# Products of a constant table that nobody reads, in TensorE's queue around two attentions and the experts

## The chip, the cores and the metric

One Trainium2 chip, all 8 NeuronCores. Every core runs the same program on its own inputs; the cores don't exchange data. The metric is device time in microseconds of the slowest core, as a median of several executions. Engines: TensorE (PE) multiplies, its weight loads are shown apart (PEld), VectorE (DVE), ScalarE (ACT), GpSimd (POOL), and SyncE (SP), which issues DMAs. PEclk is the granted share of TensorE's full clock.

## The reference

A two-layer block on 2048 tokens of width 128, fp32. Each layer adds an attention and a feed-forward part to its input, both fed from the same normalised tokens. What matters here:

```python
x = L0_attn_x                                  # (1, 2048, 128)
xn = layernorm(x)
x = x + softmax_attention0(xn) + ternary_ffn(xn)      # 16 heads of 8, causal, over all 2048 tokens
xn = layernorm(x)
x = x + linear_attention(xn) + block(xn)
# block: h = x + softmax_attention1(rmsnorm(x)); y = h + moe(rmsnorm(h))
# moe: 8 experts, hidden 384, top 2 by router softmax; silu(x wg) * (x wu) @ wd
```

## The kernel before

Layer 0 is computed in full on every core. In layer 1 each core computes keys and values of all tokens, but its own 256 of the 2048 queries (every eighth token), and its own tokens through the experts. So the first softmax attention ("a0") is the long part, 16 jobs (4 query chunks of 512 by 4 groups of 4 heads), and the second one ("a1") has 4 jobs.

**An attention.** A softmax needs each query's maximum first. For that TensorE makes scores with queries on the partitions (line 799, with a causal mask added by line 809), in units of two PSUM banks, and DVE reduces them (line 996). There are two slots for units, so TensorE may fill one while DVE reduces the other; `pe.wait_ge(unit_used, u - 1)` is the wait for a slot. Queries and keys are split into bf16 parts whose products are summed over 48 rows; the two banks of a unit come from the two halves of the array's rows. When a job's maxima are complete, they are transposed (a "turn" unit, line 815) and sent by DMA into rows 48 and 49 beside the queries. Then come the scores with keys on the partitions (line 857, 50 rows, three PSUM banks in a ring), ScalarE's exponential (line 928), GpSimd's clearing of the triangle at diagonal tiles (line 960), and the product with the values (line 879: `probs` by 9 columns, four heads in four column groups, fp32). At a job's end ScalarE copies the context (line 949), and TensorE and DVE divide, transpose and project it (lines 820, 825 and 842: units "norm", "flip" and "proj").

**What else is in the queue.** The ternary feed-forward network's products (line 890 up, line 896 down; `hidden` between them through ScalarE and GpSimd) fill the first attention: before its first scores, and again in its end. While the first maxima are being made, DVE also splits keys and queries of later chunks into bf16 parts (lines 271, 343 and 275), which SP's queue writes to DRAM and reads back in the layout that TensorE needs.

**The order.** A planner (`Plan`) fixes one order of events for every engine ahead of time, from estimated costs and due times; each engine walks through `events` in that order, with semaphores between them. `events` holds units, scores, products and network products. The jobs go by query chunk 3, 2, 1, 0, so the last four jobs have one chunk of keys, all four of its tiles diagonal, with widths of 512, 384, 256 and 128 queries.

**The experts** are a block of their own after the second attention: a normalisation over own tokens (DVE line 1666 on, GpSimd), transposes (line 1578), the router (line 1583), then per expert 6 gate and up products (line 1603) and 6 down products (line 1592).

`rows64` is a constant bf16 table of 128 by 256 (two identity-like halves), loaded at the start and used as weights of the mask products.

Of the kernel before, what the change touches and what calls it, by code (L numbers as in the profile page):

```python
# [13 lines left out]
P = 128  # L14
# [393 lines left out]
class Clock:  # L408
# [12 lines left out]
    def idle(self):  # L421
        return max(self.issue, *self.half)
# [35 lines left out]
class Plan:  # L458
# [17 lines left out]
    def merge(self):  # L476
# [105 lines left out]
        while s < len(groups) * SB or m < len(groups) or first or special or others or network:  # L582
# [53 lines left out]
            else:  # L636
# [19 lines left out]
               for prs in (((0, 1),) if kc == cq and 2 * P * (i + 1) <= CH else ((0,), (1,)))] for cq in range(NC)],  # L656
# [3 lines left out]
             network=[unit for n in ORDER  # L660
                      for unit in (*[("up", n, g) for g in range(F0 // P)], *[("down", n, i) for i in range(TC)])])
# [7 lines left out]


def attention(nc, core, ps, tag, plan, c, qs, ks, values, masks, wo, base, out, q_staged, k_staged, probs, probs_free=(),
              more_loads=None, scalar_loads=None, before=None, base_ready=None, network=None, others=None, aside=None, between=None):

# [8 lines left out]
    jobs, units, groups, events = plan.jobs, plan.units, plan.groups, plan.events  # L684
# [72 lines left out]
    with nc.Block() as block:  # L757
# [20 lines left out]
        def _(pe):  # L778
# [4 lines left out]
            def unit(u):  # L783
# [4 lines left out]
                if kind == "max":  # L788
# [5 lines left out]
                    if kc not in k_here:  # L794
                        pe.wait_ge(*k_staged[kc])
                        k_here.add(kc)
                    for m, pr in enumerate(prs):
                        for half in range(2):
                            ins = pe.matmul(ps[:, bank + half, m * w:(m + 1) * w],  # L799
                                            qs[rows(half, False), cq, 2 * j + pr, i * P:(i + 1) * P],  # L800
                                            ks[rows(half, False), 2 * j + pr, kc * CH:kc * CH + w],
                                            start=(m == 0), stop=masked is None, skip_group_check=True)
# [36 lines left out]
                else:  # L839
                    pe.wait_ge(unit_used, plan.flip[n] + 1)  # L840
                    for i in range(TQ):
                        ins = pe.matmul(ps[:, bank, i * P:(i + 1) * P], ctx_cols[:, n % 2, i * P:(i + 1) * P], wo[:],
                                        start=True, stop=True)
                ins.then_inc(unit_made, 1)

            def scores(k, s):
                n, (t, skip, masked) = groups[k]
# [36 lines left out]
            def network_product(b):  # L884
# [12 lines left out]
                                        start=(g == 0), stop=(g == G - 1))  # L897
                ins.then_inc(scored, 1)

            for kind, n in events:  # L900
                if kind == "unit":
                    unit(n)
                elif kind == "scores":
                    scores(n // SB, n % SB)
                elif kind == "network":
                    network_product(n)
                elif kind == "product":
                    product(n)

        @block.scalar  # L910
        def _(act):
# [628 lines left out]
            (xn_ready, norms.made(0, NC)))  # L1540


def experts(nc, core, ps, ident, powers, weights, weights_in, small_in, hid, acc, w_router, g2, order, out):

    U = E * HC
    G = 4
# [20 lines left out]
    with nc.Block() as block:  # L1567
        @block.sync
        def _(sp):
            sp.wait_ge(added, E * OT)  # L1570
            sp.dma_start(out.rearrange("(o p) d -> p o d", p=P), acc[:]).then_inc(stored, 16)
            sp.wait_ge(stored, 16)

        @block.tensor
        def _(pe):
            pe.wait_ge(tok_ready, OT)
            for o in range(OT):
                ins = pe.transpose(ps[:, 7, o * P:(o + 1) * P], normed[:, o, :], ident[:])  # L1578
# [119 lines left out]
def build(nc, a, out):  # L1698
    with ExitStack() as outer:
# [28 lines left out]
        with ExitStack() as ctx0:  # L1728
# [28 lines left out]
            def next_layer_loads(sp):  # L1757
# [4 lines left out]
            attention(nc, w0, ps, "a0", EVERY, c, qs, ks, values,  # L1762
                      (lambda these, part, i, kc, w: c["future"][these, part], None),
                      wo, x, x, full(q_staged[0]), full(k_staged[0]), probs, parts_stored, next_layer_loads, before=front, base_ready=(biased, 1),
                      network=(cols, fcT, projT, hidden, tern, m1, uT, gate, tern_made), aside=norms.early(),
                      between={7 * (i + 1): split for i, split in enumerate(late)})


        with ExitStack() as ctx1:
# [19 lines left out]
            with ExitStack() as early:  # L1789
# [20 lines left out]
                           lambda these, part, heads: late_rows[these, part].rearrange("p (h q) -> p h q", h=heads)),  # L1810
                          wo, norms.xn_own, hid_own, full(q_staged[1]), full(k_staged[1]), probs1, more_loads=router_loads,
                          scalar_loads=expert_loads, before=front, base_ready=own_there,
                          others=linear_units)
            experts(nc, w1, ps, ident, c["powers"], (gates, ups, downs[:]), (experts_in, 48), (small_in, 48), hid_own, x_own,
                    w_router, g2, order, out)


# [70 lines left out]
```

## Time and profile before

| | before |
|---|---|
| median of 3 runs | 689.01 us (687.56 to 697.8) |
| the profiled execution | 687.06 us |
| its slowest core's span | 685.2 us |
| spans of all cores | 672.0 to 685.2 us |
| mean granted clock of the cores | 0.900 to 0.924 |
| PE / DVE / ACT busy, slowest core | 596.9 (87%) / 506.6 (74%) / 403.0 us (59%) |

Busy is the union of an engine's instruction times. A matmul's end is modelled, so a busy TensorE may still be issuing slowly. A clock of 0.5 is 1.2 GHz and a clock of 1.0 is 2.4 GHz; a mean between them is a mixture of stretches at either.

### The profile page before, as it was taken

The numbers are of one execution on the slowest core, as the hardware profiler recorded it, in microseconds if no ns is written. First come the engines' busy times: TensorE is split into PE (matmuls) and PEld (weight loads), VectorE is DVE, ScalarE is ACT, GpSimd is POOL, SyncE is SP. The second block draws the span as 40 slices with busy tenths as digits, with TensorE's granted clock in tenths as the row PEclk, the third lists the DMA queues.
The fourth block names the chain that finished last, engine by engine and source line by source line (L and its number), as shares of the span: only waits on it lengthen the run. The fifth ranks groups of instructions, "written<-read, shape, count | busy, mean of one in ns | idle before, by whom it ended". The sixth has DMA issues, their size and how long they took to land. (4 is left out here: it accounts for less than half of the span.)

```text
span 685.2 us, 12665 instructions; the slowest of 8 cores (672.0 to 685.2 us)
## 1 busy us (share of the span) xinstructions
PE 596.9 (87%) x4978; PEld 260.6 (38%) x4978; DVE 506.6 (74%) x780; ACT 403.0 (59%) x911; POOL 122.3 (18%) x167
## 2 busy tenths in 40 slices
PE   4679889999999999999999999989775249999698
PEld 1424432323222333232333344424644004456497
DVE  5778799899999988988888888551485267991254
ACT  3512158788877877888887787554135004665342
POOL 3764220101010011010011112243553000000000
PEclk9968799999999999999999999956998556999699
DMA  5995700000000000000000000000559950000000
GB/s 134 263 238 119 148 1 1 2 1 1 1 2 1 1 1 2 1 2 2 2 1 1 2 3 2 2 1 0 174 115 226 273 128 2 2 4 2 1 1 9
DMA packets 35540, 32.11 MB, mean 47 GB/s; under 512 B 7156, under 2 KB 33924, under 8 KB 35220
## 3 DMA queue, kind: packets, MB, share of 16 engines
q1 hardware_dynamic: 31560, 26.05, 15.8%
q10 hardware_dynamic: 3920, 5.24, 2.6%
q8 instruction: 40, 0.66, 0.4%
q14 instruction: 20, 0.16, 0.1%
HBM read 21.17 MB, written 9.96 MB: 45 GB/s over the span
## 5 line engine op out<-in xcount | busy, mean ns | idle before, releaser
L996 DVE TENSOR_REDUCE a_part_max<-psum 128x2 f32<-128x1024 f32 (+3 forms) x336 | 379.2, 1170 | 60.7 <-PE psum L809 36.6
L928 ACT ACTIVATE a_probs<-psum 128x512 f32<-128x512 f32 (+8 forms) x768 | 335.1, 521 | 137.2 <-PE psum L857 73.9
L879 PE MATMUL psum<-a_probs,values 128*9 128x512 f32 (+15 forms) x1792 | 180.9, 479 | 2.1 <-POOL a_probs L960 1.7
L857 PE MATMUL psum<-qs,ks 50*128 50x512 bf16 (+3 forms) x640 | 166.6, 362 | 6.4 <-ACT a_probs L928 3.8
L799 PE MATMUL psum<-ks,qs 48*128 48x512 bf16 (+3 forms) x640 | 135.8, 359 | 10.6 <-DVE a_part_max L996 6.4
L857 PEld LDWEIGHTS psum<-qs,ks 50*128 50x128 bf16 x640 | 45.8, 94 | 159.3 <-ACT a_probs L928 139.3
L960 POOL TENSOR_SCALAR_AFFINE_SELECT a_probs<-a_probs 128x512 f32<-128x512 f32 x64 | 40.8, 638 | 330.1 <-ACT a_probs L928 329.7
L799 PEld LDWEIGHTS psum<-ks,qs 48*128 48x128 bf16 x640 | 35.6, 94 | 52.7 <-DVE a_part_max L996 32.4
L879 PEld LDWEIGHTS psum<-a_probs,values 128*9 128x9 f32 x1792 | 27.4, 89 | 56.6 <-issue 40.5
L799 PE MATMUL psum<-ks,qs_own 48*128 48x512 bf16 x96 | 24.2, 472 | 27.8 <-issue 15.6
L809 PE MATMUL psum<-future,rows 64*128 64x128 bf16 (+2 forms) x384 | 36.2, 218 | 0.0
L1025 DVE RECIPROCAL a_rden<-psum 128x16 f32<-128x16 f32 (+1 forms) x20 | 4.9, 247 | 37.2 <-PE psum L820 37.1
L809 PEld LDWEIGHTS psum<-future,rows 64*128 64x128 bf16 x384 | 25.6, 96 | 8.3 <-issue 0.5
L938 ACT ACTIVATE hidden<-psum 128x512 f32<-128x512 f32 x16 | 9.6, 597 | 29.6 <-PE psum L890 29.6
L857 PE MATMUL psum<-qs_own,ks 50*128 50x256 bf16 (+15 forms) x256 | 25.7, 235 | 0.0
L820 PEld LDWEIGHTS psum<-ident,a_ctx_rows 128*128 128x128 f32 x144 | 19.7, 210 | 12.4 <-DVE a_part_max L996 8.0
L820 PE MATMUL psum<-ident,a_ctx_rows 128*128 128x36 f32 x144 | 21.7, 298 | 1.4 <-ACT a_ctx_rows L949 1.1
L890 PE MATMUL psum<-cols,fcT 128*128 128x512 f32 x32 | 22.6, 796 | 0.0
L943 ACT COPY a_down_out<-psum 128x128 f32<-128x128 f32 x16 | 4.2, 265 | 30.1 <-PE psum L896 30.1
L896 PE MATMUL psum<-projT,hidden 128*128 128x128 f32 x128 | 21.0, 319 | 1.0 <-DVE x L1049 0.8
L1622 ACT ACTIVATE moe_silu<-psum 128x256 f32<-128x256 f32 x24 | 9.0, 383 | 20.1 <-PE psum L1603 14.3
L1627 POOL TENSOR_SCALAR n_var<-n_var 128x2 f32<-128x2 f32 x1 | 0.2, 219 | 115.0 <-DVE n_var L1672 115.0
(206 smaller groups left out, 561.9 us busy)
## 6 DMA issues: line engine op xcount, KB each, us to landing
ks<-parts SPq DMA_DIRECT2D x16, 384.0 KB, 8.1
parts<-a_probs SPq DMA_DIRECT2D x8, 384.0 KB, 3.1
qs<-parts SPq DMA_DIRECT2D x8, 384.0 KB, 6.1
parts<-a_probs SPq DMA_DIRECT2D x8, 256.0 KB, 3.6
gates<-in_tables SPq DMA_DIRECT2D x1, 2048.0 KB, 9.7
parts<-parts SPq DMA_DIRECT2D x4, 384.0 KB, 5.5
gates<-in_wg ACTq DMA_DIRECT2D x1, 1536.0 KB, 12.5
ups<-in_wu ACTq DMA_DIRECT2D x1, 1536.0 KB, 18.5
```

Source lines behind the costliest of these rows:

```text
L799: ins = pe.matmul(ps[:, bank + half, m * w:(m + 1) * w], qs[rows(half, False), cq, 2 * j + pr, i * P:(i + 1) * P], ks[rows(half, False), 2 ...
L809: ins = pe.matmul(ps[:, bank + half, 0:len(prs) * w].rearrange("p (m w) -> p m w", w=w)[:, :, masked + after:], c["rows64"][these, part], ...
L820: ins = pe.matmul(ps[:, bank, i * HR:(i + 1) * HR], ctx_rows[:, n % 2, i * P:(i + 1) * P], heads_of_rows, start=True, stop=True)
L857: ins = pe.matmul(bank[:, m, skip:W], ks[rows(half, True), 2 * j + pr, t * P:(t + 1) * P], qs[rows(half, True), cq, 2 * j + pr, skip:W], s ...
L879: ins = pe.matmul(ps[32 * g:32 * g + D + 1, O0, skip:W], values[:, t, HQ * j + g, :], probs[:, k % RING, g % 2, g // 2, skip:W], start=(t ...
L890: ins = pe.matmul(ps[:, bank_of(b), :], fcT[:, what * P:(what + 1) * P], cols[:, n * CH:(n + 1) * CH], start=True, stop=True)
L896: ins = pe.matmul(ps[:, bank_of(b), 0:P], relu[:, g, what * P:(what + 1) * P], projT[:, g, :], start=(g == 0), stop=(g == G - 1))
L928: act.activation(probs[:, k % RING, half, prs[0]:prs[-1] + 1, skip:W], ps[:, bank_of(b), :].rearrange("p (h q) -> p h q", h=HB)[:, :, skip:W],
L938: act.activation(relu[:, g, :], ps[:, bank_of(e), :], ACT.Relu).then_inc(exped, 1)
L960: pool.affine_select(out=corner, in_=corner, compare_op=ALU.is_ge, fill=0.0, base=0, pattern=[[0, 2], [0, 2], [1, masked]], channel_multip ...
L996: dve.tensor_reduce(part_max[live, b, :, kc].rearrange("p (h m i) -> p h m i", h=2, m=2)[:, :, prs[0]:prs[-1] + 1, i], ps[live, bank:bank ...
L1622: act.activation(silu[:, u % G, :], ps[:, u % G, 0:OWN], ACT.Silu).then_inc(silued, 1)
```

## The change

A helper `idle(bank, count)` issues products of `rows64` with itself, 128x128 weights by 256 columns, into a PSUM bank that the next real product overwrites, or that holds nothing. No engine waits for them or reads them. Their places:

- in both attentions, for each unit of maxima ahead of the first scores (`early_idle`): three before an unmasked unit, one before a masked one, behind the unit's waits;
- in the first attention (`late_idle`), from the second unit after the last turn unit on: two after every scores and every product event;
- at the start of the experts' block: 36, ahead of the wait for the normed tokens.

```diff
+                    if early_idle and u < first_scored:
+                        idle(bank, 1 if masked is not None else 3)
                     for m, pr in enumerate(prs):
                         for half in range(2):
                             ins = pe.matmul(ps[:, bank + half, m * w:(m + 1) * w],
...
+            def idle(bank, count):
+                tile = c["rows64"][:].rearrange("p a b -> p (a b)")
+                for _ in range(count):
+                    pe.matmul(ps[:, bank, 0:2 * P], tile[:, 0:P], tile, start=True, stop=True, skip_group_check=True)
...
+            first_scored = events[next(i for i, (kind, _) in enumerate(events) if kind == "scores") - 1][1]
+            maxima_over = False
             for kind, n in events:
                 if kind == "unit":
                     unit(n)
+                    maxima_over = late_idle and n >= plan.turn[len(jobs) - 1] + 2
...
+                if maxima_over and kind in ("scores", "product"):
+                    idle(1, 2)
...
+            tile = idle[:].rearrange("p a b -> p (a b)")
+            for _ in range(36):
+                pe.matmul(ps[:, 0, 0:2 * P], tile[:, 0:P], tile, start=True, stop=True, skip_group_check=True)
             pe.wait_ge(tok_ready, OT)
...
-                      network=(cols, fcT, projT, hidden, tern, m1, uT, gate, tern_made), aside=norms.early(),
+                      early_idle=True, late_idle=True, network=(cols, fcT, projT, hidden, tern, m1, uT, gate, tern_made), aside=norms.early(),
...
-                          others=linear_units)
-            experts(nc, w1, ps, ident, c["powers"], (gates, ups, downs[:]), (experts_in, 48), (small_in, 48), hid_own, x_own,
+                          others=linear_units, early_idle=True)
+            experts(nc, w1, ps, c["rows64"], ident, c["powers"], (gates, ups, downs[:]), (experts_in, 48), (small_in, 48), hid_own, x_own,
```

TensorE's queue has 274 products more: 81, 134, 23 and 36 at the four places. The lines of the file move with the change: 799 becomes 801, 857 becomes 865, 879 becomes 887, 890 becomes 898. The queues of the other engines stay as they were.

TensorE, first maxima of the first attention, where unmasked units begin beside up products of the network. Before:

```order
L829 MATMUL psum<-ident,tern 128x128 x4
L830 MATMUL psum<-uT,m 128x512
L799 MATMUL psum<-ks,qs 128x512 x4
L890 MATMUL psum<-cols,fcT 128x512
L799 MATMUL psum<-ks,qs 128x512 x2
L890 MATMUL psum<-cols,fcT 128x512
L799 MATMUL psum<-ks,qs 128x512 x2
```

With the change:

```order
L831 MATMUL psum<-ident,tern 128x128 x4
L832 MATMUL psum<-uT,m 128x512
L852 MATMUL psum<-rows 128x256 x3
L801 MATMUL psum<-ks,qs 128x512 x2
L852 MATMUL psum<-rows 128x256 x3
L801 MATMUL psum<-ks,qs 128x512 x2
L898 MATMUL psum<-cols,fcT 128x512
L852 MATMUL psum<-rows 128x256 x3
L801 MATMUL psum<-ks,qs 128x512 x2
```

Three added products (the rows named `rows`) now stand ahead of each pair for a maximum, between the network product and it.

TensorE, end of the first attention: one stretch of scores (`qs,ks`) and products with values. Before:

```order
L857 MATMUL psum<-qs,ks 128x256
L879 MATMUL psum<-a_probs,values 9x512 x4
L857 MATMUL psum<-qs,ks 128x256 x3
L879 MATMUL psum<-a_probs,values 9x384 x4
L857 MATMUL psum<-qs,ks 128x128 x4
L857 MATMUL psum<-qs,ks 128x512 x2
L879 MATMUL psum<-a_probs,values 9x256 x4
```

With the change:

```order
L865 MATMUL psum<-qs,ks 128x256
L852 MATMUL psum<-rows 128x256 x2
L887 MATMUL psum<-a_probs,values 9x512 x4
L852 MATMUL psum<-rows 128x256 x2
L865 MATMUL psum<-qs,ks 128x256
L852 MATMUL psum<-rows 128x256 x2
L865 MATMUL psum<-qs,ks 128x256
L852 MATMUL psum<-rows 128x256 x2
L865 MATMUL psum<-qs,ks 128x256
L852 MATMUL psum<-rows 128x256 x2
L887 MATMUL psum<-a_probs,values 9x384 x4
```

Where scores followed each other directly, each now has two added products behind it, and the product with the values too.

TensorE, from the second attention's last projection into the experts. Before:

```order
L825 MATMUL psum<-ident,a_ctx_tok 128x128 x2
L842 MATMUL psum<-wo,a_ctx_cols 128x128 x2
L757 UNCONDITIONAL_BRANCH
L1574 UNCONDITIONAL_BRANCH
L1578 MATMUL psum<-ident,moe_normed 128x128 x2
L1583 MATMUL psum<-w_router,moe_cols 128x8 x2
```

With the change:

```order
L827 MATMUL psum<-ident,a_ctx_tok 128x128 x2
L844 MATMUL psum<-wo,a_ctx_cols 128x128 x2
L757 UNCONDITIONAL_BRANCH
L1587 UNCONDITIONAL_BRANCH
L1591 MATMUL psum<-rows 128x256 x36
L1594 MATMUL psum<-ident,moe_normed 128x128 x2
L1599 MATMUL psum<-w_router,moe_cols 128x8 x2
```

The 36 stand between the change of blocks and the transposes of the normed tokens.

## Rows read from the trace of the kernel before

**Rows 1.** the cores: span and mean granted clock
```profile
core 2: 676.6 us, clock 0.919
core 6: 685.2 us, clock 0.900
```

**Rows 2.** the page, part 2: granted TensorE clock in tenths, 40 slices of the span
```profile
PEclk9968799999999999999999999956998556999699
```

**Rows 3.** windows of core 6: stretch and length, busy us by engine, PEclk, DMA
```profile
35.30:93.30 58.00, 48.01 (x223) 22.99 (x223) 46.53 (x50) 9.55 (x21) 27.00 (x27) 0.76 0.66 143
35.30:55.10 19.80, 16.80 (x64) 5.61 (x65) 14.92 (x16) 1.79 (x3) 12.71 (x9) 0.57 0.92 200
432.20:484.30 52.10, 47.82 (x302) 20.34 (x297) 17.52 (x81) 26.61 (x72) 18.75 (x28) 0.71 0.01 1
444.60:470.70 26.10, 23.31 (x132) 7.06 (x128) 9.91 (x48) 14.41 (x40) 9.45 (x16) 0.50 0.00 1
558.60:577.00 18.40, 14.92 (x103) 5.26 (x105) 15.13 (x17) 4.72 (x10) 0.00 (x0) 0.50 0.00 1
647.10:652.20 5.10, 4.55 (x13) 3.64 (x14) 2.40 (x15) 0.76 (x2) 0.00 (x0) 0.50 0.01 2
652.20:685.20 33.00, 30.14 (x186) 27.61 (x185) 15.32 (x44) 11.38 (x26) 0.00 (x0) 1.00 0.02 5
```

**Rows 4.** windows of core 2: first maxima, and the end of the first attention
```profile
38.70:92.50 53.80, 44.33 (x223) 21.06 (x223) 46.66 (x50) 9.55 (x21) 25.47 (x25) 0.82 0.65 153
431.60:477.80 46.20, 41.40 (x302) 18.98 (x297) 17.50 (x81) 26.49 (x73) 18.75 (x28) 0.85 0.01 2
```

**Rows 5.** timeline of core 6, TensorE, first maxima: start, length, what, idle before
```profile
47.84 0.61 PE L799 MATMUL psum<-ks,qs 48*128 48x512 bf16 x2
50.38 0.61 PE L799 MATMUL psum<-ks,qs 48*128 48x512 bf16 x2
64.59 0.39 PE L799 MATMUL psum<-ks,qs 48*128 48x512 bf16 x2
65.97 0.39 PE L799 MATMUL psum<-ks,qs 48*128 48x512 bf16 x2
72.81 0.61 PE L799 MATMUL psum<-ks,qs 48*128 48x512 bf16 x2 [3.36 <-DVE a_part_max L996]
```

**Rows 6.** timeline of core 6, DVE, first maxima
```profile
60.53 7.10 DVE L996 TENSOR_REDUCE a_part_max<-psum 128x2 f32<-128x1024 f32 x6
```

**Rows 7.** timeline of core 6, TensorE, end of the first attention
```profile
451.42 0.61 PE L879 MATMUL psum<-a_probs,values 128*9 128x128 f32 x8 [1.72 <-POOL a_probs L960]
458.83 0.39 PE L857 MATMUL psum<-qs,ks 50*128 50x128 bf16 x3
469.75 0.39 PE L857 MATMUL psum<-qs,ks 50*128 50x128 bf16 x3
```

**Rows 8.** core 4, the same place: timeline of TensorE
```profile
457.60 0.28 PE L857 MATMUL psum<-qs,ks 50*128 50x128 bf16 x3
465.13 0.30 PE L857 MATMUL psum<-qs,ks 50*128 50x128 bf16 x3
```

**Rows 9.** window of core 4: one job at full clock
```profile
457.60:465.10 7.50, 6.62 (x60) 2.52 (x56) 0.55 (x2) 6.23 (x17) 2.51 (x4) 1.00 0.00 0
```

**Rows 10.** groups of TensorE's instructions by form: busy us, mean ns
```profile
L799 PE MATMUL psum<-ks,qs 48*128 48x512 bf16 x448 | 108.7, 396 | 7.6 <-DVE a_part_max L996 5.0 <-DVE fcT L1036 1.0 <-DVE projT L1039 0.5
L809 PE MATMUL psum<-future,rows 64*128 64x128 bf16 x192 | 30.7, 219 | 0.0
L809 PE MATMUL psum<-future,rows 64*128 64x256 bf16 x64 | 11.6, 270 | 0.0
```

**Rows 11.** timeline of core 6, TensorE, second attention: keys land
```profile
558.64 1.03 PE L799 MATMUL psum<-ks,qs_own 48*128 48x512 bf16 x4 [7.20 <-DMA ks<-parts]
```

**Rows 12.** timeline of core 6, TensorE: the experts' first product
```profile
647.08 0.69 PE L1578 MATMUL psum<-ident,moe_normed 128*128 128x128 f32 x2 [4.42 <-DVE moe_normed L1676]
```

**Rows 13.** timeline of core 6, DVE: the experts' first instruction
```profile
643.66 0.49 DVE L1666 BATCH_NORM_STATS2 n_st<-hid_own 128x6 f32<-128x128 f32 x2 [0.53 <-PEq L757]
```

More of the change, by code:

```diff
@@ L671, in attention @@
 def attention(nc, core, ps, tag, plan, c, qs, ks, values, masks, wo, base, out, q_staged, k_staged, probs, probs_free=(),
-              more_loads=None, scalar_loads=None, before=None, base_ready=None, network=None, others=None, aside=None, between=None):
+              more_loads=None, scalar_loads=None, before=None, base_ready=None, network=None, others=None, aside=None, between=None, early_idle=False, late_idle=False):
     W, TQ, HB, SB = plan.W, plan.TQ, plan.HB, plan.SB
@@ L1540, in layer1_front, with experts @@
             (xn_ready, norms.made(0, NC)))
-def experts(nc, core, ps, ident, powers, weights, weights_in, small_in, hid, acc, w_router, g2, order, out):
+def experts(nc, core, ps, idle, ident, powers, weights, weights_in, small_in, hid, acc, w_router, g2, order, out):
     U = E * HC
```

## The prediction, made before the changed kernel ran

> **What bounds the kernel now.** The spans of the cores come first: the slowest core sets the time, and core 6 (685.2 us) ends 8.6 us behind core 2 (676.6 us) on the same program, at a lower mean clock, 0.900 against 0.919 [rows 1]. The clock line of the page says where [rows 2]: near full speed through the middle, with dips at slices 3 to 5, 27 and 28, 31 to 34 and 38. Those are the four places that the change touches. The windows put numbers on them, for core 6 [rows 3] and core 2 [rows 4]. Over the 58.0 us of first maxima in the first attention the mean granted clock is 0.76, so (1 - 0.76) / 0.5 x 58.0 = 27.8 us ran at the lower level (1.2 GHz instead of 2.4); on core 2 it is 19.4 us of 53.8. The first attention's end lasts 52.1 us on core 6 and 46.2 on core 2, with 30 and 14 us at the lower level; that difference is most of the 8.6 us. TensorE was busy 23.3 of 26.1 us there at 0.50, so it was not idle when it ran slowly. The second attention's first maxima ran wholly at 0.50 (18.4 us from the landing of the keys on), and so did the start of the experts (5.1 us).
>
> In the first maxima the unit to watch is one pair of products for a maximum with one network product behind it, from one L799 row to the next: 2.54 us at the lower level (47.84 to 50.38), 1.38 at the upper (64.59 to 65.97) [rows 5]. DVE's reductions run back to back at 7.10 / 6 = 1.18 us [rows 6]. So TensorE is the later of the two at either level, by little at the upper one. In the end of the first attention the unit is a job: four key tiles of falling width, with 16 score events and 4 products. From one job's 128-column scores to the next job's it takes 10.92 us at half clock on core 6 [rows 7] and 7.53 at full clock on core 4 [rows 8].
>
> **What one added product costs.** It is 128 rows by 128 columns of weights in bf16, with 256 columns moving. No such product is in the trace. Of the nearest, 256 columns take 270 ns and 128 take 219 [rows 10], so 128 more columns cost 51 ns and 256 cost 0.10 us of TensorE's stream at the upper level, the level at which nearly all of them ran; at half clock twice that, 0.20. The real product's waits for its PSUM slot, for queries and for keys stand ahead of the added ones in TensorE's queue: these are not in the wait but behind it, and push the real product back. They are covered only where DVE still works 1.18 us on the other slot and TensorE has nothing else to do.
>
> **First maxima, first attention.** 33 units: 9 with a mask get one product each, 24 get three, 81 in all. Three cost 0.31 us at the upper level and 0.61 at the lower. Some 20 of the 24 have a network product beside them and lie on TensorE's path: 20 x 0.31 = 6.2 us at most; short waits absorb a little, and I take 5. The wait of 3.36 us before 72.81 [rows 5], behind bf16 splits on DVE, stays, since DVE sets it. The other side is the clock. Core 6 did eight such cycles at the lower level: four before 55.1, at 0.57 [rows 3], and four from 72.81, whose L799 pair takes 0.61 us like the slow ones [rows 5]. That is 8 x (2.54 - 1.38) = 9.3 us, if none stays. The start has few added products (one per masked unit, none at the weights' transposes), so I give back half, 4.7, and 0.8 at the transposes: net -0.5 on core 6. The bounds are -6 (all given back, half of the cost hidden) and +10 (5 + 8 x 0.61, nothing given back). Core 2 with fewer slow cycles gets 2 back: +3.
>
> **End of the first attention.** From the second unit after the last turned maximum on (near 440 us) two products follow every score event and every product: 134, 40 to a job, so 3.35 jobs. At full clock 40 x 0.102 = 4.1 us are added to a job. Two products on the two halves of the array's rows overlap now: a pair of 512 columns takes 0.39 us [rows 5], and one of them has a mean of 0.396 [rows 10]. An added product uses all 128 rows and stands between the scores, so pairs come apart: 16 scores average 320 columns, 8 x 0.13 = 1.0 us at most; I take 0.6. Hidden is what TensorE idles now, 7.5 - 6.6 = 0.9 us [rows 9], and 0.5 more between products: 7.53 + 4.1 + 0.6 - 1.4 = 10.8 us. ScalarE, 6.2 us per job [rows 9], has room. So a job at full clock with the added work takes what a job at half clock takes without it. Core 6: 3.35 x -0.1 = -0.3; part of the 1.72 us wait for GpSimd's clearing is filled [rows 7], -1.0; and its 4.6 us at full clock before 444.6 grow by 3.3 / 7.53, +2.0: net +0.7. Core 2, mostly at full clock: 3.35 x 3.3 = 11.1, less 14 us of half clock given back at (10.92 - 7.53) / 10.92 = 0.31 each, 4.3, less 1.7: +5.1. The bounds for core 6 are -9 (clock full, added products free) and +27 (clock low: 3.35 x 40 x 0.20).
> The Trainium skill, TensorE: Matmul & The Clock Gate, Part 3 (The mechanism), has it that products on different row groups run at once, which the rows bear out (0.39 us for two); by it an added full-height product costs more than its own columns wherever it parts such a pair. Counting every pair as lost would add 0.4 us to a job.
>
> **Second attention's first maxima.** 15 units get 23. TensorE waits for keys until 558.64 [rows 11]; then three added products stand between their landing and the product that DVE waits for: 3 x 0.20 = +0.6. Later units have some room beside 1.18 us on DVE. If the clock rises, up to 3 of the 18.4 us come back; but the added products end where scores begin, and it may fall again. I take +0.5, bounds -3 and +2.
>
> **Experts.** 36 are issued at the block's start, ahead of the wait for normed tokens. TensorE idled 4.42 us before 647.08 [rows 12]; DVE's first instruction of the block is at 643.66 [rows 13], so some 3.5 us are open. The 36 take 3.7 us at full clock and 7.3 at half, and they begin at half. If the level rises under way it is some 5.9, so the transposes and all behind them are 2.4 us late. In return the 5.1 us at 0.50 [rows 3] run at full clock, -2.5. Net 0, bounds -2.5 and +3.8.
>
> **Sum.** Core 6: 685.2 - 0.5 + 0.7 + 0.5 + 0 = 685.9. Core 2: 676.6 + 3 + 5.1 + 0.5 + 0 = 685.2. The cores come together, and the slowest barely moves: +0.7 us on a profiled execution of 687.06 us (1.9 over its span). The median of the runs shown is 689.01; with +0.7, rounded up, **690 us**.
>
> **The rivals.** (1) Faster: the added products fall into waits after all, and the clock stays up at all four places. Core 6: -9.3 - 9 - 3 - 2.5 = -24, to 661; core 2, with less to win: -3.5 - 4.3 - 3 - 2.5 = -13, to 663. The slowest core is then near 664, the time 668 us. For it: the dense stretch from 652.2 keeps 1.00 [rows 3]. Against it: where the products stand in the queue. Chance 0.14. (2) Slower: the clock stays at half in the end of the first attention although products are added. Each costs 0.20 then: +27, and +5 at the first maxima: 721 us. It decides from 4.1 us per job over now on (13.8 us in all). For it: that stretch was 89% busy at 0.50 [rows 3], so being busy was no help. Against it: full-height products near the end ran at 1.00. Chance 0.10. (3) Something between holds the cores: the second softmax's keys come by DMA, and TensorE sat 7.20 us for them [rows 11]. If that landing does not follow TensorE, gains and losses ahead of it vanish: 689 us. Chance 0.12. (4) More activity on eight cores lowers the level granted in the middle. Over the 339 us from 93.3 to 432.2 a level of 0.95 would already cost 17 us, so this ends above 706. Windows of dense work show 1.00. Chance 0.02.
> The Trainium skill, TensorE: Matmul & The Clock Gate, Part 1 (Seeing it yourself), speaks against the change here: dense products on three or more cores of a die bring the clock down to 13/16. An estimate from that page for the middle is 339 x 3/13 = +78 us. This case's dense stretch from 652.2, with all cores at the same work, was granted 1.00, so the trace does not agree.
>
> **How the numbers follow.** The forecast has 0.62. A measurement of this kernel can tell about 2%, 13.8 us, from no change. Below 675: most of rival 1, 0.13. Above 703: rivals 2 and 4, less their mild forms, 0.11. Within: 0.76. For 8 in 10 the range goes 13 us down, half-way into rival 1, and 12 up, for a job at 14 us: 677 to 702.
>
> **What would show it.** Right: core spans within some 6 us of each other; mean clocks above 0.93; a job in the end of the first attention near 11 us at clock 1.00; the cycle at the first maxima at 1.70 us; the experts' last added product ending after the tokens are ready. Wrong: a job of 8 to 9 us (added products covered), one near 19 (clock low), or spans further apart than before.

## The result, and the profile after

The changed kernel took 703.38 us (median of four executions; 701.98 to 704.03 apart from one disturbed execution at 736.86, which is left out of the ratio), against 688.28 us of the kernel before. The ratio is 1.0234, with an interval of 1.0196 to 1.0272: slower, by some 15 us and outside the range of the prediction, while the interval leaves open whether by more than 2%. The profiled execution took 702.74 us.

The cores after (core, span, mean granted clock), which answer to [rows 1]:

```profile
core 1: 701.0 us, clock 0.937
core 2: 690.6 us, clock 0.940
core 6: 700.1 us, clock 0.937
```

The granted clock in 40 slices, core 1, which answers to [rows 2]:

```profile
PEclk9969999999999999999999999999989656999899
```

The clock rose, on core 6 from 0.900 to 0.937, and the kernel still got slower. The dips at slices 27 and 28 are gone; those of the first maxima, of the second attention and of the experts' start are still there. A better clock is no gain by itself.

The same stages as in [rows 3], core 6 (stretch and length, busy us by engine as in [rows 3], granted clock, DMA): first maxima, end of the first attention, first maxima of the second attention from the keys' landing, experts from the first gates on.

```profile
37.00:96.40 59.40, 54.16 (x304) 27.25 (x303) 46.91 (x49) 9.51 (x21) 25.72 (x25) 0.86 0.62 140
436.90:498.80 61.90, 60.82 (x436) 27.35 (x431) 17.57 (x81) 30.38 (x72) 18.84 (x28) 1.00 0.00 1
573.30:584.70 11.40, 9.70 (x40) 2.05 (x40) 8.99 (x12) 0.00 (x0) 0.00 (x0) 0.50 0.00 0
665.20:700.10 34.90, 31.96 (x196) 29.19 (x195) 17.54 (x58) 11.80 (x27) 0.00 (x0) 1.00 0.02 5
```

Core 2, which answers to [rows 4]:

```profile
35.60:97.60 62.00, 56.33 (x304) 28.57 (x305) 47.04 (x49) 9.56 (x21) 25.49 (x26) 0.83 0.64 131
434.20:497.50 63.30, 62.24 (x436) 27.70 (x431) 17.56 (x81) 30.38 (x72) 18.82 (x28) 0.97 0.00 1
```

The end of the first attention is where the time went. On core 6 it is 61.9 us at clock 1.00, where it was 52.1 us at 0.71; on core 2 it is 63.3 against 46.2. The bounds of the stages, read off in the same way on all eight cores, give these means in us: first maxima 55.6 before and 60.9 after (+5.3); end of the first attention 49.2 and 62.3 (+13.1); keys to scores of the second attention 10.6 and 11.4 (+0.8); from the last product with wo to the end 43.2 and 43.1 (no difference).

**One cycle of first maxima at full clock**, core 1 (TensorE's timeline: start, length, what), which answers to [rows 5]:

```profile
69.65 0.39 PE L801 MATMUL psum<-ks,qs 48*128 48x512 bf16 x2
70.94 0.49 PE L852 MATMUL psum<-rows 128*128 128x256 bf16 x3
71.36 0.39 PE L801 MATMUL psum<-ks,qs 48*128 48x512 bf16 x2
```

From one pair for a maximum to the next are 1.71 us (69.65 to 71.36), 1.38 before.

**A job at full clock**, core 4 (TensorE's timeline: start, length, what, idle before; then the window), which answers to [rows 8, 9]:

```profile
451.85 0.23 PE L865 MATMUL psum<-qs,ks 50*128 50x128 bf16 x1
...
465.61 0.23 PE L865 MATMUL psum<-qs,ks 50*128 50x128 bf16 x1
...
451.85:465.61 13.76, 13.76 (x98) 1.00 0.01 2
```

A job takes 13.76 us and TensorE has no idle time left in it. Predicted were 10.8. What stands inside shows on core 6, TensorE's products and then its weight loads:

```profile
465.87 0.33 PE L865 MATMUL psum<-qs,ks 50*128 50x384 bf16 x1
466.13 0.39 PE L852 MATMUL psum<-rows 128*128 128x256 bf16 x2
466.46 0.28 PE L865 MATMUL psum<-qs,ks 50*128 50x256 bf16 x1
466.67 0.39 PE L852 MATMUL psum<-rows 128*128 128x256 bf16 x2
466.99 1.04 PE L887 MATMUL psum<-a_probs,values 128*9 128x512 f32 x8
```
```profile
465.86 0.09 PEld L865 LDWEIGHTS psum<-qs,ks 50*128 50x128 bf16 x1
466.13 0.11 PEld L852 LDWEIGHTS psum<-rows 128*128 128x128 bf16 x2 [0.17 <-issue]
466.45 0.09 PEld L865 LDWEIGHTS psum<-qs,ks 50*128 50x128 bf16 x1 [0.21 <-issue]
```

Read the starts. The stream of an instruction is its columns at one per clock cycle: 256 columns are 0.107 us at 2.4 GHz. A score of 256 columns is followed by an added product 0.21 us later (466.46 to 466.67); one of 384 columns, 0.160 us, after 0.26 (465.87 to 466.13). Both times 0.10 us are left over. From the first of two added products to the next score are 0.33 us (466.13 to 466.46), where their 512 columns make 0.21: 0.11 us left over. The rows of weight loads (PEld) narrow it down: the added products' weight load starts only when the score is through, after 0.17 us of waiting, and the score's only when the added ones are through. Its row starts together with its own product, 0.10 us after the last column of the one before, so the rows show that nothing runs in this time, not what fills it. A weight load lasts 0.09 to 0.10 us in its row, so one exposed load would fit; that the array first has to empty is not excluded. Call this 0.10 us, at each change between a product on half of the array's rows and one on all of them, a turn (the "turn" units of the planner are something else).

Before the change two scores on the two halves of the rows ran on top of each other (0.39 us for a pair [rows 5]). Now the pairs are parted by the added products. The working of 13.76 starts from here: a job had 5 groups of scores with products on all rows between them, 10 turns; now each of the 16 scores stands alone, 32 turns.

### The profile page after: what moved, and what is told of

It reads as the page before. It is cut to its first block and busy times, and to the rows that moved or that the text cites. A ratio compares the mean times of both kernels' runs of the same rounds, so it can differ in the third digit from the quotient of the medians.

```text
span 701.0 us, 13213 instructions; the slowest of 8 cores (690.6 to 701.0 us)
## 1 busy us (share of the span) xinstructions
PE 627.5 (90%) x5252; PEld 277.1 (40%) x5252; DVE 506.2 (72%) x780; ACT 406.9 (58%) x911; POOL 121.2 (17%) x167
## 5 line engine op out<-in xcount | busy, mean ns | idle before, releaser
L941 ACT ACTIVATE a_probs<-psum 128x512 f32<-128x512 f32 (+8 forms) x768 | 338.5, 521 | 145.5 <-PE psum L865 80.2
L887 PE MATMUL psum<-a_probs,values 128*9 128x512 f32 (+15 forms) x1792 | 174.9, 464 | 0.4 <-ACT a_ctx_rows L962 0.4
L865 PE MATMUL psum<-qs,ks 50*128 50x512 bf16 (+3 forms) x640 | 169.8, 353 | 4.9 <-ACT a_probs L941 2.7
L801 PE MATMUL psum<-ks,qs 48*128 48x512 bf16 (+3 forms) x640 | 134.5, 357 | 1.8 <-DVE a_part_max L1009 0.8
L865 PEld LDWEIGHTS psum<-qs,ks 50*128 50x128 bf16 x640 | 47.5, 93 | 153.2 <-ACT a_probs L941 127.0
L852 PE MATMUL psum<-rows 128*128 128x256 bf16 x238 | 50.5, 300 | 30.0 <-issue 16.6
L801 PEld LDWEIGHTS psum<-ks,qs 48*128 48x128 bf16 x640 | 35.3, 94 | 35.3 <-DVE a_part_max L1009 21.6
L887 PEld LDWEIGHTS psum<-a_probs,values 128*9 128x9 f32 x1792 | 27.0, 88 | 51.1 <-issue 37.1
L852 PEld LDWEIGHTS psum<-rows 128*128 128x128 bf16 x238 | 17.9, 102 | 68.8 <-issue 51.6
L865 PE MATMUL psum<-qs_own,ks 50*128 50x256 bf16 (+15 forms) x256 | 25.4, 232 | 0.0
L801 PE MATMUL psum<-ks,qs_own 48*128 48x512 bf16 x96 | 24.1, 467 | 0.4 <-DVE a_part_max L1009 0.2
L822 PEld LDWEIGHTS psum<-ident,a_ctx_rows 128*128 128x128 f32 x144 | 17.7, 191 | 10.8 <-DVE a_part_max L1009 8.0
L822 PE MATMUL psum<-ident,a_ctx_rows 128*128 128x36 f32 x144 | 19.3, 278 | 1.1 <-ACT a_ctx_rows L962 0.9
L904 PE MATMUL psum<-projT,hidden 128*128 128x128 f32 x128 | 19.5, 304 | 0.8 <-DVE x L1062 0.8
```

Of the source, the lines that this page charges most:

```text
L801: ins = pe.matmul(ps[:, bank + half, m * w:(m + 1) * w], qs[rows(half, False), cq, 2 * j + pr, i * P:(i + 1) * P], ks[rows(half, False), 2 ...
L822: ins = pe.matmul(ps[:, bank, i * HR:(i + 1) * HR], ctx_rows[:, n % 2, i * P:(i + 1) * P], heads_of_rows, start=True, stop=True)
L852: pe.matmul(ps[:, bank, 0:2 * P], tile[:, 0:P], tile, start=True, stop=True, skip_group_check=True)
L865: ins = pe.matmul(bank[:, m, skip:W], ks[rows(half, True), 2 * j + pr, t * P:(t + 1) * P], qs[rows(half, True), cq, 2 * j + pr, skip:W], s ...
L887: ins = pe.matmul(ps[32 * g:32 * g + D + 1, O0, skip:W], values[:, t, HQ * j + g, :], probs[:, k % RING, g % 2, g // 2, skip:W], start=(t ...
L904: ins = pe.matmul(ps[:, bank_of(b), 0:P], relu[:, g, what * P:(what + 1) * P], projT[:, g, :], start=(g == 0), stop=(g == G - 1))
```

## The experiments

Each kernel is the changed one with parts left out or altered. An added product is nobody's input, so each of them computes the whole reference. Line numbers shift by a few from kernel to kernel: added products stand in L852, L857 or L858, scores in L865, L870 or L871, products of values in L887, L892 or L893.

**The parts by themselves.** The diff of each, against the changed kernel:

```diff
e1_no_late, at the first attention's call:
-                      early_idle=True, late_idle=True, network=(cols, fcT, projT, hidden, tern, m1, uT, gate, tern_made), aside=norms.early(),
+                      early_idle=True, network=(cols, fcT, projT, hidden, tern, m1, uT, gate, tern_made), aside=norms.early(),
e2_late_only: the first attention with late_idle=True alone; at the second attention and the experts
-                           others=linear_units, early_idle=True)
+                           others=linear_units)
-            for _ in range(36):
+            for _ in range(0):
e3_experts_only: both attentions' calls without the two arguments, range(36) kept
e4_first_only: the first attention with early_idle=True alone, the rest as in e2_late_only
```

> The changed kernel without the 134 products in the end of the first attention; the other three places stay. Theory A (that end lost most: it went from 46-52 to 62-63 us): the time falls by 10 to 14 us against the changed kernel, to 689 to 693 us, a ratio to the kernel before of 1.002 to 1.007; what stays is the loss of the first maxima, some 5 us, less what the slow cores win. Theory B (the loss is shared among all places, or comes from a lower supply to all cores): the time stays above 697 us.

> Only the 134 products in the end of the first attention. Theory A: that end lasts 62 to 63 us on every core as in the changed kernel, at full clock, a job takes 13.8 us, and the time is 10 us over the kernel before, 697 to 700 us. Theory B: under 694 us.

> Only the 36 products at the start of the experts. From the changed kernel's trace the tokens' transposes start 2.5 to 3 us late and everything behind them runs at full clock and gives 2.5 to 3 us back: ratio 0.998 to 1.002. If the gain were real without the other places, 0.996.

> Only the 81 products at the first maxima of the first attention. Theory A (each three cost their columns, 0.32 us, in the chain, and the clock gives back little because it is low in nearly the same stretches): the stage from the first maximum to the first score lasts 59 to 62 us, 5 more than before, and the time is 4 to 6 us over, 692 to 694. Theory B (the stage's loss comes from something else, as the arrival of keys): the stage is as before.

Measured against the kernel before: e1_no_late 1.0070 (1.0039 to 1.0101), e2_late_only 1.0175 (1.0128 to 1.0223), e3_experts_only 0.9999 (0.9970 to 1.0028), e4_first_only 1.0067 (1.0036 to 1.0099). So the end of the first attention costs 12 us by itself, where 10 was expected, the first maxima 5, the experts nothing, and 1.0070 with 1.0175 makes the 1.0234 of the whole within the intervals. The 12 us come through to the end: the DMA of the second attention's keys does not hide them. In e2_late_only the two jobs with all their added work take 13.75 us on each of the eight cores, at clock 1.00, so neither the other places nor the core matter for it. Core 0, the job that is 7.53 us at full clock in the kernel before, from its 128-column scores to the next job's (all-engine window: length, then busy us of PE, PEld, DVE, ACT and POOL, then PEclk and DMA):

```profile
465.89:479.64 13.75, 13.75 (x97) 5.19 (x96) 0.55 (x2) 7.57 (x17) 2.56 (x4) 1.00 0.00 1
```

**Which rows, how many columns, which places** (only the end of the first attention has added products in these). idle_half takes 64 rows of the same table, those on which the score ahead of it stands (rows 0 to 63 behind a product of values), with 256 columns, and writes PSUM bank 1 or 3 where the others write bank 1; idle_narrow takes all 128 rows and 16 columns:

```diff
 e5_late_half_rows, behind a score:
-                    idle(1, 2)
+                    idle_half(n % 2, 2)
 e6_late_grouped:
-                if maxima_over and kind in ("scores", "product"):
-                    idle(1, 2)
+                if maxima_over and kind == "product":
+                    idle(1, 10)
 e7_late_narrow:
-                    idle(1, 2)
+                    idle_narrow(1, 2)
```

> Only the first attention's end has added products (134, two behind each event), and those behind scores use just the 64 rows of the array on which the score ahead of them stands; those behind a product of values use rows 0 to 63. Columns as before: 256 each. Theory A (what made a job 13.76 us instead of 10.8 is the turn between 64 rows and all 128: 0.106 us of exposed weight load at some 20 places, and score pairs that come apart): here the next score stands on the other half and can run beside the added ones, so a job at full clock is 9 us or less. Theory B (the added products cost their columns and pitch one after another, whatever rows they use, 40 x 0.12 us over the 7.53 us and more): a job stays at 12 to 14 us and the ratio at that of e2_late_only, 1.0175. If A holds and the clock is still granted in full, the ratio is 0.995 to 1.000; if A holds and the level falls back to 1.2 GHz, a job at that level is 11 to 15 us and the ratio 1.00 to 1.02.

> Only the first attention's end, and the same 40 full-height products of 256 columns for a job, but all behind the products of values (ten behind each of four) and none behind scores. Theory A (turns between half and all rows): 16 places with a turn are gone and the score pairs stay together, so a job at full clock is 7.53 + 40 x 0.107 - what TensorE idled, some 11 to 11.8 us; ratio near 1.010. Theory B (columns and pitch alone): 13.8 us as in e2_late_only, ratio 1.0175. Rival C (ten products in a row stand in front of the scores that ScalarE needs next, so ScalarE runs dry for 1.1 us four times a job): a job of 12 to 13 us, with ScalarE idle before its first exponential of a tile.

> Only the first attention's end, with the same number and place of the 134 full-height products, but 16 columns instead of 256. Theory A (turns): the columns nearly vanish (0.007 us each) but about 0.2 us at each of 20 events stays, so a job at full clock is 10 us or more (7.53 + 20 x 0.2 - 1.4). Theory B (columns): a job of 7.6 us at full clock, hardly more than without them. With so few columns I expect the clock to go low as in the kernel before; then a job is 10.9 us by B and 13 or more by A. Ratio 1.000 by B, 1.010 or more by A.

e7_late_narrow decides, and more clearly than expected: with a sixteenth of the columns the kernel is slower still, 1.027 (1.0217 to 1.0324, from two executions only). Its core 1, TensorE at full clock and then at the lower level, and the windows of one job and of the stage:

```profile
441.40 0.39 PE L870 MATMUL psum<-qs,ks 50*128 50x512 bf16 x1
441.72 0.21 PE L857 MATMUL psum<-rows 128*128 128x16 bf16 x2
441.86 0.39 PE L870 MATMUL psum<-qs,ks 50*128 50x512 bf16 x1
...
449.19 0.39 PE L870 MATMUL psum<-qs,ks 50*128 50x256 bf16 x1
449.51 0.22 PE L857 MATMUL psum<-rows 128*128 128x16 bf16 x2
449.67 0.39 PE L870 MATMUL psum<-qs,ks 50*128 50x256 bf16 x1
```
```profile
459.95:475.60 15.65, 15.65 (x98) 6.46 (x99) 3.01 (x20) 7.58 (x17) 2.55 (x4) 0.50 0.00 1
...
432.00:499.60 67.60, 66.53 (x438) 31.56 (x431) 17.51 (x81) 30.00 (x72) 18.80 (x28) 0.65 0.00 1
```

From one 512-column score to the next are 0.46 us at full clock (441.40 to 441.86), 0.25 more than its own 0.21. At the lower level it is 0.48 for 256 columns, whose stream is 0.21 there: 0.27 more. Most of either is two turns, and they hardly depend on the level; the loads' own rows don't either (0.09 to 0.10 us at both). That speaks for the load as what is exposed, and it is no proof. A job takes 15.65 us at 0.50 instead of 10.92 [rows 7].

e5_late_half_rows keeps the 256 columns and takes the new turns away: 1.0004 (0.9980 to 1.0027). Its core 5, the timeline, then the windows of the job named above and of the last one (from one norm product, L822, to the next):

```profile
458.47 0.39 PE L858 MATMUL psum<-rows 64*128 64x256 bf16 x2
458.60 0.48 PE L871 MATMUL psum<-qs,ks 50*128 50x512 bf16 x2
458.82 0.47 PE L858 MATMUL psum<-rows 64*128 64x256 bf16 x4
459.23 0.30 PE L893 MATMUL psum<-a_probs,values 128*9 128x128 f32 x4
```
```profile
456.29:464.93 8.64, 8.63 (x99) 4.56 (x98) 0.55 (x2) 6.39 (x17) 2.14 (x4) 1.00 0.01 2
...
460.82:469.60 8.78, 8.78 (x80) 3.98 (x80) 0.55 (x2) 4.77 (x14) 3.03 (x5) 1.00 0.00 0
```

Two scores of 512 columns with their four added products take 0.63 us (458.60 to 459.23); on all rows the same two events would be 2 x (0.32 + 0.33) = 1.3 us. The same job at full clock takes 7.53 us in the kernel before, 8.64 here and 13.75 in e2_late_only; the last one takes 7.07, 8.78 and 11.13. These 5.1 us less than in e2_late_only are more than the turns: the added products' columns, too, now run beside work on the other half. The stage is 51.4 us at a clock of 0.93, against 49.2 on the mean of the cores before, and 48.4 to 51.9 in the other runs that leave it as it was: the clock gave back about what the products cost, and no more.

e6_late_grouped keeps rows and columns and has fewer turns: 1.0069 (1.0036 to 1.0103), with jobs of 12.13 and 11.08 us at clock 1.00, on core 0:

```profile
448.66 1.27 PE L852 MATMUL psum<-rows 128*128 128x256 bf16 x10
449.86 0.39 PE L865 MATMUL psum<-qs,ks 50*128 50x512 bf16 x2
451.23 0.41 PE L887 MATMUL psum<-a_probs,values 128*9 128x128 f32 x8 [0.99 <-POOL a_probs L973]
```
```profile
441.06:453.19 12.13, 10.74 (x97) 5.85 (x96) 4.92 (x19) 6.59 (x17) 6.39 (x10) 1.00 0.01 2
453.19:464.27 11.08, 10.68 (x98) 5.83 (x97) 4.83 (x30) 6.48 (x17) 2.56 (x4) 1.00 0.01 1
```

The pair of scores is whole again. TensorE is busy 10.7 us in a job, 3.0 less than in e2_late_only, with the same number of products, columns and rows in the same PSUM bank: theory A, though the ratio came out lower than the 1.010 expected. The first of the two jobs is longer, with a wait for GpSimd's clearing (0.99 us here). The kernel before has that wait in the same job (1.72 us [rows 7]), so it is no sign of rival C; whether ScalarE's waits cost anything here is not shown.

**The last four.** The narrow products of e7_late_narrow once more, now on the rows of the score ahead of them; one half-height product instead of two; and at the first maxima the narrow ones, and one instead of three:

```diff
 e12_late_half_narrow:  idle_half(n % 2, 2) with 16 columns
 e11_late_half_one:     idle_half(n % 2, 1)
 e9_first_narrow:       idle_narrow(bank, 1 if masked is not None else 3)
 e10_first_one:         idle(bank, 1)
```

> Only the first attention's end, with the same number and place of added products as in e7_late_narrow, 16 columns each, but on the 64 rows of the score ahead of them instead of all 128 (e7_late_narrow: a job of 15.65 us at the lower level against 10.92 in the kernel before; ratio 1.027). Theory A (the price is the turn between half and all rows, and the parted pairs): a job of 10.9 to 12 us at the lower level, ratio 1.000 to 1.006. Theory B (the price is the number of products and weight loads, whatever their rows): 15 us or more again, ratio near 1.027.

> Only the first attention's end, on half of the array's rows as in e5_late_half_rows (ratio 1.0004, last job 8.78 us at full clock against 7.07 in the kernel before on the cores that had the full clock), with one added product behind a score instead of two (24 for a job instead of 40). If the clock were still granted, a job would be near 7.8 us and the stage 5 us shorter than before: 0.993. If not, a job at the lower level is 11 to 12.5 us and the ratio 1.000 to 1.007. I expect the second.

> Only the first attention's first maxima, the same 81 full-height products at the same places, but 16 columns instead of 256. In the narrow run of the end of the attention such a product took 0.040 us behind another one and each turn between half and all rows 0.10 us more. Theory A (at this place the added products stand between a network product on all rows and a score pair on half, so no turn is new, and their own time is all they cost): a cycle at the upper level goes from 1.38 to 1.50 us, the stage is longer by 2 us at most (20 x 0.12), against 5 in e4_first_only; ratio 1.001 to 1.003. Theory B (turns are new here too): 1.7 us for a cycle as with 256 columns, ratio near e4_first_only's 1.0067.

> Only the first attention's first maxima, with one product of 256 columns for every unit (33 instead of 81). If the price is the columns in TensorE's queue: a cycle of 1.49 us at the upper level, +2 us for the stage, ratio 1.003. If the clock gives something back once fewer products are paid for, the stretches at the lower level are shorter than in the kernel before (23 us on the mean of the cores) and the ratio is below 1.000; in e4_first_only with three products they were 17 to 24 us, so I expect no such gift.

e12_late_half_narrow: 0.9983 (0.9955 to 1.0012). The number of products and of weight loads is that of e7_late_narrow; the rows differ, and for half of the scores the PSUM bank, which e6_late_grouped had kept. A job at 0.50, core 3:

```profile
456.15:467.38 11.23, 10.97 (x99) 5.54 (x97) 4.96 (x32) 6.39 (x18) 2.46 (x4) 0.50 0.01 1
```

11.23 us instead of 15.65: theory B is out, and 4.4 us of a job at the lower level are turns and parted pairs. At full clock the job of 7.53 us takes 7.60 here (core 0), so 40 narrow products without a new turn are all but free. e11_late_half_one: 0.9992 (0.9972 to 1.0012). I had expected the lower level throughout; the stage was at 0.93 (49.7 us on core 6, its last job 8.35), so one product kept as much clock as two. It still gained nothing that can be measured.

e9_first_narrow, 1.0046 (1.0025 to 1.0068), and e10_first_one, 0.9991 (0.9962 to 1.0021): the cycles of first maxima at full clock, core 1 of the one and core 2 of the other, each between an L801 pair and the next:

```profile
65.40 0.39 PE L801 MATMUL psum<-ks,qs 48*128 48x512 bf16 x2
65.72 1.12 PE L903 MATMUL psum<-cols,fcT 128*128 128x512 f32 x2
66.68 0.22 PE L857 MATMUL psum<-rows 128*128 128x16 bf16 x3
66.84 0.39 PE L801 MATMUL psum<-ks,qs 48*128 48x512 bf16 x2
```
```profile
64.76 0.39 PE L801 MATMUL psum<-ks,qs 48*128 48x512 bf16 x2
65.08 1.12 PE L898 MATMUL psum<-cols,fcT 128*128 128x512 f32 x2
66.05 0.27 PE L852 MATMUL psum<-rows 128*128 128x256 bf16 x1
66.25 0.39 PE L801 MATMUL psum<-ks,qs 48*128 48x512 bf16 x2
```

1.44 us with three narrow products, 1.49 with one of 256 columns, 1.71 with three of them in the changed kernel, 1.38 without [rows 5]. Here the price is columns alone, 0.11 us for 256: a network product on all rows already stood ahead of the pair on half, so no turn is new. I had expected 1.50 for the narrow ones and 1.49 for the single one, and ratios of 1.001 to 1.003 and 1.003; the first ratio came out above, the second below. The stage's means over the cores are 57.0, 57.5 and 60.9 us (the changed kernel). They are 55.6 in the kernel before, and between 55.0 and 56.9 in the eight runs that leave this stage as it was, so only the three wide products stand clear of that spread. The ratios don't rank as the cycles do (e9_first_narrow is 0.0055 above e10_first_one). What sets that difference stays open; in the profiled executions the end of the first attention, where both have the same program, was 51.0 us in the one and 48.4 in the other. The lower level lasted 24 us of the stage in the one and 22 in the other, so no time given back by the clock is seen in either.

e8_experts_16:

```diff
-            for _ in range(36):
+            for _ in range(16):
```

> Only the experts, with 16 products instead of 36. In e3_experts_only (ratio 0.9999) the transposes came 2.6 us late behind the 36 and the part up to the end was shorter by some 2.5. Theory A (the two balance, and the lateness is the queue of added products alone): 16 at the lower level take 3.3 us and fit the wait of 3.5 us, so the tokens' transposes are not late; if the clock still rises before the gate the ratio is 0.996, if it doesn't the part behind is as in the kernel before and the ratio 1.000. Theory B (the lateness comes from something else, such as what TensorE waits for at the norm): still 2 us late, ratio 1.000 to 1.004.

The ratio is 0.9978 (0.9946 to 1.0010). Core 4, TensorE, the added products and the tokens' transposes:

```profile
635.82 3.57 PE L1591 MATMUL psum<-rows 128*128 128x256 bf16 x16 [1.00 <-PEq L757]
639.25 0.69 PE L1594 MATMUL psum<-ident,moe_normed 128*128 128x128 f32 x2
```

The same two in the changed kernel, core 6:

```profile
657.60 6.65 PE L1591 MATMUL psum<-rows 128*128 128x256 bf16 x36 [0.99 <-PEq L757]
664.09 0.38 PE L1594 MATMUL psum<-ident,moe_normed 128*128 128x128 f32 x2
```

From the first added product to the transposes are 3.43 us with 16 and 6.49 with 36. In the kernel before, the transposes come 3.4 us after the block's first DVE instruction [rows 12, 13], on every core, and so they do here: the lateness was the queue of added products, theory A. Whether a gain is left is not settled, as the interval reaches from 3.7 us faster to 0.7 slower. No version that was measured beats the kernel before beyond its interval.

## Why the prediction was wrong

**What one product costs** by its columns was right: 0.10 us was predicted at full clock, 0.11 measured. What it does to its neighbours was not.

**First maxima.** The cycle was predicted at 1.70 us and is 1.71. What the clock gives back was mis-sized. Core 6 was to get 4.7 + 0.8 us back; it went from 58.0 to 59.4 us (+1.4 instead of -0.5), and core 2 from 53.8 to 62.0 (+8.2 instead of +3). Over eight cores the mean time at the lower level fell from 23.1 to 20.1 us only (from 27.3 to 17.1 on core 6, but it rose from 19.2 to 21.7 on core 2), and the stage grew by 5.3: close to the 5 us of the products, with almost nothing returned. e1_no_late and e4_first_only had 19 us at the lower level and stages of 60.5. Part of core 6's slow cycles were not the kernel's but that execution's: on the same program the lower level lasted from 19.2 to 27.3 us on the eight cores before, and I sized what the clock gives back from the worst of them.

**End of the first attention: the step that failed.** "7.53 + 4.1 + 0.6 - 1.4 = 10.8 us" for a job; measured 13.76, with the clock at 1.00 as this step assumed. I counted columns and parted pairs, and not the turns. An estimate with the parts as measured: 7.53 + 40 x 0.107 (4.3) + 22 new turns x 0.106 (2.3) + parted pairs 1.0 - 1.4 = 13.7. (The 22 are the 32 turns less the 10 that were there; 16 scores of 320 columns on average, of which half ran beside the other half, are 8 x 0.13. The 1.4 of hidden work is carried over from the prediction: 0.9 is idle time that was there [rows 9] and is gone, the other 0.5 no run shows. e6_late_grouped puts turns and parted pairs together at 3.0 us, where this sum has 3.3.) The same numbers give e7_late_narrow less e12_late_half_narrow at the lower level: 22 x 0.107 = 2.4, and pairs at twice the time, 2.1; sum 4.5, measured 4.4. By this estimate, of the missing 3 us in a job 2.3 are turns, 0.4 the pairs that I took at 0.6 instead of 1.0, 0.2 the columns. 3.35 jobs make 10 us of it, and the stage came out at +9.8 on core 6 (predicted +0.7) and +17.1 on core 2 (predicted +5.1). The prediction also took one job for all. The stage's three whole jobs on core 6 were 9.68, 12.30 and 10.92 us before and 15.73, 13.75 and 13.75 after, so what was added to one ranges from 1.5 to 6.1 us. The clock did what the step said: "a job at full clock with the added work takes what a job at half clock takes without it" fell for the price of the work.

The Trainium skill, TensorE: Matmul & The Clock Gate, Part 2 (LDWEIGHTS, loading the stationary operand), puts a weight load at its columns over 1.2 in ns, whatever its rows. By that, 128 columns are 107 ns, an estimate; the loads' own rows have 0.09 to 0.10 us on 50 rows and on 128 alike, and the turns 0.10 to 0.11 us at either level, so the trace is near it. The same page, Part 3 (The mechanism), has a load pulled ahead of running products when it goes to a row group that is free or to a background weight buffer, and lists overlap only where the row groups differ. Two added products on the same rows follow each other by 0.107 us here, with the load hidden: the trace agrees with the background buffer and not with that "only". Between half the rows and all of them, which share rows, nothing overlapped here.

**Second attention's first maxima**: +0.5 predicted, +0.8 measured, at 0.50 throughout. **Experts**: the transposes came 3.1 us late on core 6 (predicted 2.4), and from them to the end are 36.0 us instead of 38.1, -2.1 (predicted -2.5). Over all cores the means are 2.7 later and 2.8 shorter, so the two cancel, as said, and e3_experts_only at 0.9999 shows it.

**The sum** by the stages of core 6: first maxima +1.4, end of the first attention +9.8, keys to scores +0.8, experts +1.0, the rest +1.9 (a start 1.7 us later among it), together 14.9 from 685.2 to 700.1 us. It was to be +0.7. Of the signs that the prediction named, mean clocks above 0.93, the cycle at 1.70 us and added products that end after the experts' tokens are ready were seen. A job near 11 us was not, nor were the cores within 6 us of each other: they are 10.4 apart.

**The rivals.** None of the four came. The slow one, 721 us, wanted the clock low at the end of the first attention; e7_late_narrow shows that case (0.65 over the stage and 67.6 us), but for narrow products. The point it named, 4.1 us more for a job than at present, was passed in another way: at full clock a job takes 6.2 us more than its 7.53. The DMA of the keys hid nothing. The range ended at a job of 14 us and 702 us, because I had put no loss at the first maxima into the same case; the two misses together passed it.

## What to carry to other kernels

Before a filler goes into TensorE's queue, look at which rows of the array its neighbours use: beside products on half of the rows it has to stand on the same half. Otherwise it costs two turns of 0.10 us and the overlap of the neighbours on top of its own columns: 3.0 us of a job here, beside 4.3 for the columns of 40 products. On the right half even the columns ran mostly beside other work (1.1 us more for a job). A granted clock that rises is no gain until the work that raised it is paid: here 62 us at 1.00 stood against 49 us at a mix of both levels. And what a clock gives back is sized on the mean of the cores, not on the one that happened to be slowest in one profile.

## What the runs showed of the hardware

The granted clock has a third value in the later runs. On core 4 of e8_experts_16 it is 0.82 over the last 11 us of the experts (0.81 in the records), where the kernel before and the changed one were at 1.00:

```profile
650.00:660.00 10.00, 10.00 (x66) 9.28 (x65) 4.97 (x14) 2.68 (x7) 0.00 (x0) 1.00 0.00 0
660.00:671.00 11.00, 11.00 (x55) 9.83 (x54) 4.32 (x12) 2.71 (x8) 0.00 (x0) 0.82 0.01 2
```

It lasted 6 to 26 us for a core, most of it in the experts' products, on one die in e1_no_late to e4_first_only and on both in the others, which ran on other chips; in e5_late_half_rows to e8_experts_16 up to 6.3 us of it lay earlier, between the two attentions. Ratios compare kernels on one chip; that the kernel before has this level there too is likely, but no trace shows it. The Trainium skill, TensorE: Matmul & The Clock Gate, Part 1 (Seeing it yourself), gives 13/16 for dense products on three or more cores of a die; these runs agree for the experts, and not for the some 330 us in the middle, where TensorE was busy 98% of the time on all eight cores before (323 of 331 us) and all runs kept 1.00 but for 2 to 10 us at the lower level.
